# Deformable convolution block: the evacuation moves to ScalarE, the residual is added by a transfer

### Which function is being tuned?

```python
def _L0_conv_ref(x, w_off, b_off, w_dcn, b_dcn):
    off = (sigmoid(conv2d(x, w_off, b_off, 1, 1)) - 0.5) * 2.0    # two offsets per channel and pixel
    ...                                                            # bilinear sample of x at (pixel - offset)
    sampled = v00*(1-wy)*(1-wx) + v01*(1-wy)*wx + v10*wy*(1-wx) + v11*wy*wx
    return conv2d(sampled, w_dcn, b_dcn, 1, 1)

def _L1_conv_ref(x, w1, b1, w2, b2):
    pooled = x.mean(axis=(2, 3))
    hdn = relu(pooled @ w1 + b1)
    kernels = (hdn @ w2 + b2)              # a 3x3 depthwise kernel for each image and channel
    return depthwise_conv(x, kernels)

x = x + _L0_conv_ref(_gn(x), w_off, b_off, w_dcn, b_dcn)     # called y below
x = x + _L1_conv_ref(_gn(x), w1, b1, w2, b2)
```

### What was edited?

DVE no longer evacuates `dc`. ACT does it, chunk e = i-4 first thing in step i, with bias and sum but without the residual. When both halves are done, POOL issues a DMA that adds the residual to the ring slot in place (`accum_op=ALU.add`), and `y_square` on ACT, later in the same step, waits for that DMA. The transfers of `residual` leave SP. As the sum of y now lacks x, the mean of y is put together from it and the mean of x (`my`, and `xdev`, `pooled_x` with one more small product in `hidden`). Two memsets clear ring pads in the beginning, which the adding DMA would otherwise read unset.

```diff
-            def residual(n):                                       # on SP
-                b, j = divmod(n, CHUNKS)
-                k = y_at(n)
-                wait(sp, dw_mm, Q * (n - YS + 1))
-                if n >= YS:
-                    sp.wait_ge(y_sh[(n - YS) % HS], ring(n - YS, HS, h_dmas))
-                sp.dma_start(yr[:, k:k + NB], xr[b, j]).then_inc(r_in[n % YS], 16)
...
+            def evacuate(n):                                       # on ACT
+                b, j = divmod(n, CHUNKS)
+                k = y_at(n)
+                wait(act, dw_mm, Q * (n - YS + 1))
+                if n >= YS:
+                    act.wait_ge(y_sh[(n - YS) % HS], ring(n - YS, HS, h_dmas))
+                for q in range(Q):
+                    act.wait_ge(dcn_mm, Q * n + q + 1)
+                    nc.scalar.activation(yr[:, k:k + NB, q, 1:PAIRS + 1],
+                                         dc[:, q, 0:NB * PAIRS].rearrange("p (k w) -> p k w", w=PAIRS),
+                                         ACT.Identity, bias=db[b % 2][:, q:q + 1],
+                                         accum_out=ys1[b % 2][:, q, j:j + 1]).then_inc(y_done, 1)
...
             def y_square(n):
-                act.wait_ge(y_done, Q * (n + 1))
+                act.wait_ge(r_in[n % YS], ring(n, YS, r_dmas))
...
             for i in range(TOTAL):                                 # ACT's steps
                 c, e = i - DW_STEP, i - DCN_STEP - 1
+                if e >= 0:
+                    evacuate(e)
...
+            evacuate(LAST - 3)
+            finish_both(TAIL)
             y_square(LAST - 3)
-            finish_both(TAIL)
+            evacuate(LAST - 2)
+            finish_both(TAIL + 1)
             y_square(LAST - 2)
-            finish_both(TAIL + 1)
             finish_both(TAIL + 2)
+            evacuate(LAST - 1)
+            evacuate(LAST)
             y_square(LAST - 1)
             y_square(LAST)
             y_totals(B - 1)
...
-            def evacuate(n):                                       # on DVE
...
-                    nc.vector.scalar_tensor_tensor(
-                        out=y, in0=dc[:, q, 0:NB * PAIRS].rearrange("p (k w) -> p k w", w=PAIRS),
-                        scalar=db[b % 2][:, q:q + 1], in1=y, op0=ALU.add, op1=ALU.add,
-                        accum_out=ys1[b % 2][:, q, j:j + 1]).then_inc(y_done, 1)
...
-            for i in range(TOTAL - 1):
+            for i in range(TOTAL):
                 select(i)
                 blend(i)
-                if 0 <= i - DCN_STEP:
-                    evacuate(i - DCN_STEP)
...
                 tt(rx[:], xn[:, V_EPS], half[:], ALU.pow).then_inc(x_step, 1)
-                pool.wait_ge(x_step, at + 6)
+                tt(xdev[b % 2][:], xn[:, 0:1], mean, ALU.subtract).then_inc(x_step, 1)
+                pool.wait_ge(x_step, at + 7)
...
+            def add_residual(n):                                   # on POOL, first thing in step n + 4
+                b, j = divmod(n, CHUNKS)
+                k = y_at(n)
+                pool.wait_ge(y_done, Q * (n + 1))
+                pool.dma_start(yr[:, k:k + NB], xr[b, j], accum_op=ALU.add).then_inc(r_in[n % YS], 16)
...
+            nc.gpsimd.memset(yr[:].rearrange("p k q w -> p (k q w)")[:, STILES * SW:STAGED * Q * PW], 0.0).then_inc(cleared, 1)
+            nc.gpsimd.memset(yr[:, STAGED:, :, 0:PW:PW - 1].rearrange("p k q e -> p (k q) e"), 0.0).then_inc(cleared, 1)
```

More of the change, by code:

```diff
@@ L60 @@
 BANDS = [(g, o) for o in range(2) for g in range(G) if 0 <= g - o <= 2]
-LOADED, LOADED_LATE = 16 * 6, 16 * 4
-X_STEPS, Y_STEPS = 6, 10
+LOADED, LOADED_LATE = 16 * 6, 16 * 5
+X_STEPS, Y_STEPS = 7, 11
 LERPS = 7
@@ L88 @@
 EDGES = 4
+STAGED = -(-STILES * SW // (Q * PW))
 def y_rows(b):
@@ L111, with block_kernel @@
 SMALL = small_order()
-def block_kernel(nc, x, planes, w_off, b_off, w_dcn, b_dcn, w1, b1, w2, b2, consts, xr, w_edge, pivots, out):
+def block_kernel(nc, x, planes, w_off, b_off, w_dcn, b_dcn, w1, b1, w2, b2, consts, xr, w_edge, pivots, w1x, out):
     with ExitStack() as ctx:
@@ L176, in block_kernel @@
         pooled = sb("pooled", [P, Q])
+        pooled_x = sb("pooled_x", [P, 1])
+        xdev = [sb(f"xdev{s}", [P, 1]) for s in range(2)]
+        my = sb("my", [P, 1])
+        w1xr = sb("w1xr", [P, P])
         hid = sb("hid", [P, 2])
@@ L368, in _ @@
                     x_load(i + 2)
-                if 0 <= i - DCN_STEP:
-                    residual(i - DCN_STEP)
                 if b + 1 < B and o < STILES:
@@ L374, in _ @@
             y_shift(TAIL + 2)
-            residual(LAST - 2)
             store(TAIL - 1)
-            residual(LAST - 1)
             y_shift(TAIL + 3)
@@ L380, in _ @@
             s_shift(LAST)
-            residual(LAST)
             for n in range(TAIL + 4, TOTAL - CHUNKS):
@@ L513, in hidden @@
             def hidden(b):
-                pe.wait_ge(y_step, Y_STEPS * b + 7)
+                pe.wait_ge(y_step, Y_STEPS * b + 8)
                 if b == 0:
@@ L518, in hidden @@
                 for q in range(Q):
-                    last = nc.tensor.matmul(sm[:, C_HID:C_HID + 1], w1r[:, q], pooled[:, q:q + 1],
-                                            start=q == 0, stop=q == Q - 1)
-                last.then_inc(small, 1)
+                    nc.tensor.matmul(sm[:, C_HID:C_HID + 1], w1r[:, q], pooled[:, q:q + 1], start=q == 0, stop=False)
+                nc.tensor.matmul(sm[:, C_HID:C_HID + 1], w1xr[:], pooled_x[:], start=False, stop=True)\
+                    .then_inc(small, 1)
             def taps(b):
@@ L538, in y_bias @@
                 last.then_inc(small, 1)
-            pe.wait_ge(cleared, 3)
+            pe.wait_ge(cleared, 5)
             pe.wait_ge(first_in[STILES - 3], 16)
@@ L740, in _ @@
                     wait(act, o_done, Q * CHUNKS * (b - 1))
-                    read("wb", b - 1, wb[:], sm[:, C_WB:C_WB + Q], bias=mvy[:, 0:1])
+                    read("wb", b - 1, wb[:], sm[:, C_WB:C_WB + Q], bias=my[:])
                     act.wait_ge(small_rd, SMALL["wb", b - 1] + 1)
@@ L779, in _ @@
             act.wait_ge(o_done, Q * CHUNKS * (B - 1))
-            read("wb", B - 1, wb[:], sm[:, C_WB:C_WB + Q], bias=mvy[:, 0:1])
+            read("wb", B - 1, wb[:], sm[:, C_WB:C_WB + Q], bias=my[:])
             act.wait_ge(small_rd, SMALL["wb", B - 1] + 1)
@@ L826, in blend @@
                     .then_inc(sampled, 1)
-            def evacuate(n):
[L829 to L836, removed]
-                    nc.vector.scalar_tensor_tensor(
-                        out=y, in0=dc[:, q, 0:NB * PAIRS].rearrange("p (k w) -> p k w", w=PAIRS),
-                        scalar=db[b % 2][:, q:q + 1], in1=y, op0=ALU.add, op1=ALU.add,
-                        accum_out=ys1[b % 2][:, q, j:j + 1]).then_inc(y_done, 1)
-            dve.wait_ge(cleared, 3)
+            dve.wait_ge(cleared, 5)
             dve.wait_ge(piv, 1)
@@ L952, in y_norm @@
                 pool.wait_ge(small_rd, SMALL["ym", b] + 1)
-                tt(yn[:, M_REL], mvy[:, 0:1], nmx[b % 2][:], ALU.add).then_inc(y_step, 1)
-                pool.wait_ge(y_step, at + 1)
-                tt(yn[:, M_SQ], yn[:, M_REL], yn[:, M_REL], ALU.mult).then_inc(y_step, 1)
+                tt(my[:], mvy[:, 0:1], mx[b % 2][:], ALU.add).then_inc(y_step, 1)
+                tt(yn[:, M_SQ], mvy[:, 0:1], mvy[:, 0:1], ALU.mult).then_inc(y_step, 1)
                 pool.wait_ge(y_step, at + 2)
@@ L964, in y_norm @@
                 ts(pooled[:], pooled[:], ry[:], None, ALU.mult).then_inc(y_step, 1)
-                ts(my_neg[:], mvy[:, 0:1], -1.0, None, ALU.mult)
+                ts(pooled_x[:], xdev[b % 2][:], ry[:], float(Q), ALU.mult, ALU.mult).then_inc(y_step, 1)
+                ts(my_neg[:], my[:], -1.0, None, ALU.mult)
             def set_y_pads(b):
@@ L974, in set_y_pads @@
                        zero[:, 0:2 * Q * (k1 - k0)].rearrange("p (k e) -> p k e", e=2),
-                       mvy[:, 0:1], None, ALU.add).then_inc(y_row, 1)
+                       my[:], None, ALU.add).then_inc(y_row, 1)
                 wait(pool, e_in[b % 2], 16 * EDGES * (b // 2))
-                ts(ypad[b % 2][:].rearrange("p q w -> p (q w)"), zero[:, 0:Q * PW], mvy[:, 0:1], None,
+                ts(ypad[b % 2][:].rearrange("p q w -> p (q w)"), zero[:, 0:Q * PW], my[:], None,
                    ALU.add).then_inc(y_row, 1)
@@ L996, in y_weights @@
                 tt(tap[:], tapr[:], b2r[:], ALU.add).then_inc(y_step, 1)
-                pool.wait_ge(y_step, at + 8)
+                pool.wait_ge(y_step, at + 9)
                 ts(tap[:], tap[:], ry[:], None, ALU.mult).then_inc(y_step, 1)
-                pool.wait_ge(y_step, at + 9)
+                pool.wait_ge(y_step, at + 10)
                 tt(tap[:], tap[:], kc[:, K_CEN], ALU.add).then_inc(y_step, 1)
-                pool.wait_ge(y_step, at + 10)
+                pool.wait_ge(y_step, at + 11)
                 if b >= 2:
@@ L1014, in _ @@
             ts(npiv[:], pv[:], -1.0, None, ALU.mult).then_inc(piv, 1)
```

(9 more changed lines are left out.)

### What did one profiled run look like?

How to read it: one execution, slowest core, us unless ns; L and a number is a source line. 1 busy time by engine, 2 the same in 40 slices (tenths; PEclk the granted TensorE clock), 3 DMA queues, 4 the chain that set the end, 5 groups by cost and what they waited for, 6 DMA issues and landing times.

```text
span 1535.2 us, 28782 instructions
## 1 busy us (share of the span) xinstructions
PE 1479.6 (96%) x11468; PEld 626.7 (41%) x11468; DVE 1360.4 (89%) x1268; ACT 1050.5 (68%) x1586; POOL 349.5 (23%) x359
## 2 busy tenths in 40 slices
PE   5879889999999999999999999999999999999998
PEld 2323334444444444444444444444444444444443
DVE  5999999999998999899998999989999899989930
ACT  6767567766686767786677757777668776656533
POOL 5000603115031420405021060311403142040010
PEclk9889999999999999999999999999999999999999
DMA  7555546766776658765767657676677675756468
GB/s 260 151 174 177 145 151 198 200 201 204 227 233 203 207 174 254 211 218 174 220 218 228 199 178 233 202 229 192 193 230 229 206 212 159 212 166 200 138 173 260
DMA packets 226870, 308.60 MB, mean 201 GB/s; under 512 B 17201, under 2 KB 169137, under 8 KB 226737
## 3 DMA queue, kind: packets, MB, share of 16 engines
q1 hardware_dynamic: 225184, 305.22, 65.1%
q0 software_dynamic: 1552, 1.55, 0.3%
HBM read 190.28 MB, written 38.14 MB: 149 GB/s over the span
## 4 chain that ended last, share of the span: by engine, by line
PE 81%; DVE 15%; issue 1%; DMA 1%; ACT 1%; SPq 0%; POOL 0%; DVEq 0%; ACTq 0%; POOLq 0%
PE z L403 40%; PE dc L443 23%; PE dw L476 14%; DVE nb L794 3%; PE z L476 2%; DVE nb L814 2%; DVE nb L816 2%; DVE nb L811 2%; DVE xv L801 1%; DVE yr L837 1%; DVE nb L820 1%; DVE nb L818 1%; DVE nb L802 1%; PE sm L526 1%; DMA yh<-yr 1%
## 5 line engine op out<-in xcount | busy, mean ns | idle before, releaser
L403 PE MATMUL z<-xv,wos 128*64 128x384 f32 x4608 | 762.7, 487 | 6.4 <-DMA xv<-in_x 6.4
L403 PEld LDWEIGHTS z<-xv,wos 128*64 128x64 f32 x4608 | 328.2, 136 | 424.7 <-issue 417.6
L443 PE MATMUL dc<-sr,wds 128*32 128x384 f32 x2304 | 426.0, 515 | 27.8 <-DVE yr L837 27.0
L443 PE MATMUL dc<-sh,wds 128*32 128x384 f32 x2304 | 426.0, 515 | 0.0
L794 DVE COPY_PREDICATED nb<-mu,xv 128x2280 f32<-128x2280 uint16 x96 | 268.8, 2800 | 17.8 <-ACT mu L616 17.8
L609 ACT ACTIVATE du<-z,ob 128x768 f32<-128x768 f32 x96 | 86.4, 900 | 239.6 <-PE z L403 236.3
L443 PEld LDWEIGHTS dc<-sr,wds 128*32 128x32 f32 x2304 | 133.9, 109 | 271.1 <-issue 271.0
L476 PE MATMUL dw<-yh,wy 128*64 128x388 f32 x616 | 229.6, 494 | 0.0
L476 PE MATMUL dw<-yr,wy 128*64 128x388 f32 x616 | 229.6, 494 | 0.0
L630 ACT ACTIVATE nb<-xv 128x2292 f32<-128x2292 f32 x96 | 203.1, 2115 | 11.0 <-DVE sr L825 9.7
L816 DVE TENSOR_TENSOR nb<-nb,xv 128x1536 f32<-128x1536 f32 x96 | 169.8, 1768 | 3.3
(11 more groups left out here) (122 smaller groups left out, 1576.5 us busy)
## 6 DMA issues: line engine op xcount, KB each, us to landing
xv<-in_x SPq DMA_DIRECT2D x272, 384.0 KB, 4.6
yr<-in_xr SPq DMA_DIRECT2D x96, 392.0 KB, 6.5
out<-ot SPq DMA_DIRECT2D x96, 388.0 KB, 5.7
yh<-yr SPq DMA_DIRECT2D x178, 196.0 KB, 5.3
st<-in_planes SPq DMA_DIRECT2D x56, 576.0 KB, 8.0
sh<-sr SPq DMA_DIRECT2D x160, 194.0 KB, 2.8
sh<-sr SPq DMA_DIRECT2D x32, 145.5 KB, 2.5
yr<-in_planes SPq DMA_DIRECT2D x8, 576.0 KB, 9.5
```

Source lines behind the costliest of these rows:

```text
L403: last = nc.tensor.matmul(acc[m], weights[:, kx, :], view[:, :, kx:kx + W], start=kx == 0, stop=kx == 2)
L443: last = nc.tensor.matmul(dc[m, q, 0:NB * PAIRS], weights[:, kx, q], view[:, :, cols], start=first, stop=final)
```

### What were the times without the change?

| | |
|---|---|
| time, median of 3 runs | 1537.81 us (1537.19 to 1538.82) |
| span of the profiled execution, first to last instruction | 1535.2 us; no other time of this execution is on record |
| PE busy | 1479.6 us, 96% of the span |
| DVE busy | 1360.4 us, 89% |
| ACT busy | 1050.5 us, 68% |
| POOL busy | 349.5 us, 23% |
| DMA engines, mean busy share of queue q1 | 65.1% |
| mean granted clock of PE | 0.990 |

### Faster or slower?

About level: a run takes 0.23% less time than it did.

| | before | after |
|---|---|---|
| time, median | 1537.18 us (12 runs, 1536.2 to 1538.82) | 1533.59 us (12 runs, 1532.06 to 1535.63) |
| ratio | | 0.9977, 95% interval 0.9968 to 0.9985 |
| span of the profiled execution | 1535.2 us | 1533.7 us |

The account below looks back on a forecast made before the run. The prediction took DVE to bound the kernel until about step 19 and PE from there on. Its terms summed as 1537.8 - 22 + 1 + 7 = 1524 us, range 1513 to 1541 us.

Parts of the forecast that it names:

- the first stretch: Steps before about step 19, where DVE bounds the kernel: moving evacuation off DVE was to gain 22 us.
- the start: Ahead of the first weights: one more small POOL operation was to cost about 1 us.
- the tail: End of the kernel: the last squares of y must wait for the adding transfer, taken as 7 us with its issue.
- the gain ahead of the tail: Everything before the tail: 22 us gained in the first stretch less 1 us at the start, 21 us.
- The first term: First stretch: some 16 steps have an evacuation but no depthwise work, so DVE gives back 16 x 1.15 = 18 us.
- The second term: First stretch: PE's `deform` stops waiting for DVE's step end; 4 us on top, with its 27.0 us of waits as cap.
- The long stretch: From about step 19 on, where PE is the bound: taking evacuation from DVE was to gain nothing.
- The loop on ACT: ACT's work in every step: with an 11 us landing, some 80 steps last 1.2 us longer each, about 1620 us.

### Why was the prediction wrong?

The sum was: 22 us gained in the first stretch, 1 us lost at the start, 7 us lost in the tail, so 14 us gained. Measured: 3.6. **The step that failed is the gain ahead of the tail.** It was put at 22 - 1 = 21 us; with the change for all images but the last, which leaves the tail as it was, the kernel gained 11.5 us. The tail took back 7.9 us of these (11.5 against 3.6) where 7 were forecast. So some 9.5 of the 10.4 us that are missing were missing before the tail began. As for the measured outcome, the main cause of the small gain is that the last image pays about 8 of the 11.5 us: done in the old way the kernel took 1525.9 us, in the new way 1533.6.

**The tail, forecast at 7 us, costs 7 to 8 in the runs and 9.5 in the profiled execution.** The mechanism was foreseen: the squares of the last chunk wait for its adding transfer. That the number came out near is in part luck, as it was one price, and the real one is the sum of several, not all of them losses. The direct price is 5.0 us (0.7 to 5.7 us from the last `dc` matmul to the squares), less than the 7 taken. That it was the tail's only price was wrong. PE stands idle during the transfer, 1479.4 to 1484.3 us, its granted clock falls to 0.50, 1.2 of 2.4 GHz, and the depthwise matmuls ahead of the hidden product, on which the chain then hangs, take 5.37 us where the next ones take 2.76: 2.6 us. With seven products of unused result in that gap the clock stayed at 1.00, this stretch went from 8.9 to 6.3 us and the kernel from 1533.6 to 1531.5. The Trainium skill, "TensorE: Matmul & The Clock Gate", section "What's actually happening", says that a gate halves the array's clock after idleness; the trace agrees. A further 3.1 us went ahead of the last deformable convolution (39.3 us against 36.2): 1.6 us of it is a half-clock stretch in this execution, the slowest of twelve (0.58 granted in 1466 to 1470 us, where three kernels with the same new order in the tail have 1.00), 1.5 us is a longer pause of PE, 2.28 us instead of 0.74. The pause ends within 0.2 us of the landing of a small transfer, the last of those with samples of chunk 95 (`fe<-sr`, 24 KB). It takes 2.2 us before and with image 7 as before, and 4.3 to 5.4 us in the four traces with image 7 changed, in which the adding transfer of chunk 93 was issued up to 2 us ahead of it. No run took that one adding transfer away by itself. Behind the hidden product 1.3 us come back (39.8 us against 41.1). With only image 7 done the new way the kernel took 1545.1 us, 8.2 us more than before. That the adding transfer of the last chunk is the largest part is shown by leaving it out: 1528.3 us instead of 1533.6.

**The first stretch, forecast at 22 us, gave 13.2.** It was 18 us from DVE's lighter steps, 16 of 1.15 us, and 4 us for PE's freed wait on top. The first term was about right for a step, 1.13 us measured against 1.15, and wrong in the number of steps, 13 and not 16: DVE's lead is 13.8 us at step 16, 14.6 without the late start, and PE is only 12.4 us ahead at step 19. In between PE becomes the bound (it is busy for 20.00 of 20 us in 260 to 280 us), and it is held once at the first image's end. There the small operations of the norm run on POOL while DVE is busy. In the timeline after, one of them takes 2.69 us:

```profile
244.65 2.69 POOL L954 TENSOR_SCALAR pooled<-pooled,ry 128x2 f32<-128x2 f32 x1
```

It starts and ends within 0.3 us of DVE's instruction of 2.78 us at 244.41. The same instruction in the tail, with DVE idle, takes 0.31:

```profile
1487.18 0.31 POOL L954 TENSOR_SCALAR pooled<-pooled,ry 128x2 f32<-128x2 f32 x1
```

In the kernel before, it takes 2.98 us in the same step, and PE does not wait for it. Now PE is ahead and waits 3.5 us for the last of these operations, its clock is at 0.50 in 250 to 254 us, and the next 48 matmuls of the offsets take 10.0 us instead of 8.0. The long POOL operation agrees with the Trainium skill, "SBUF — State Buffer", section "Who interferes with whom": a VectorE instruction with two inputs in SBUF contends with a GpSimd instruction that reads SBUF. The second term was a misreading: PE's 27 us of waits were called a cap of which a part could be had on top. But PE waited because DVE was the bound; freed from the evacuation it still waits, in 60 to 290 us 3.6 us for `xv` loads and 5.7 us for something that the profile does not name. With the change for the first image only and PE's old wait put back by hand, PE waited 17.0 us again and the kernel lost only 2.0 us (1525.2 against 1523.2). The twelve steps of DVE without their evacuation were together 11.6 us shorter than before with that wait, and 13.9 without it, which is just DVE's own saving (12 x 1.15 us). So the 4 us on top of it were not there to be had.

**The start, forecast at 1 us,** cost 0.8 us (the offsets of step 0 begin on PE at 24.43 instead of 23.60 us).

**The long stretch, forecast to be unchanged,** lost 1.4 us over steps 19 to 95: one more small product at each image's end, 0.22 us in the chain, six times, makes 1.3 us. This term was not in the sum.

**The loop on ACT,** the way to a slower kernel with a landing of 11 us, did not come about: the median landing is 4.9 us and PE is busy for 40.00 of 40 us in 320 to 360 us, after step 19.

Put right, the sum is 0.8 us late, 14.6 gained by step 16, 1.4 lost up to step 19, 1.4 in the long stretch, 9.5 in the tail: 1.5 us for the two profiled executions, whose spans differ by 1.5. Without the 1.6 us of half-clock stretch that no other trace shows it is 3.1; the medians differ by 3.6.

### What carries over to other kernels?

Price a change separately for each stage with its own bound, the tail included: here the same edit is worth 14.2 us if made for the first image alone and costs 8.2 us if made for the last alone. Where an engine waits for the bottleneck, its waits are not a gain in reserve: count only what the bottleneck gives back. Here 17 us of such waits, put back, cost 2 us. A new latency on the tail's chain costs more than itself when TensorE has nothing else to do, as its clock falls and the next matmuls pay: here 2.6 us on top of 5.0. And before a trace is taken as the measure of a few microseconds, see where its own time lies among all executions.

### What had not been expected of the hardware

The adding transfers take more time of the DMA engines than the plain ones, though they land sooner. Queue q1 fell from 305.22 to 266.68 MB and from 65.1% to 58.3% of the engines' time: 38.5 MB were 6.8 points. Queue q0 rose by 38.6 MB and from 0.3% to 15.9%: 15.6 points, 2.3 times as much for the same bytes, if the rest of q1 is taken as unchanged. The median landing went from 6.5 us through the shared queue q1 to 4.9 us through q0. Here the engines had the room (their share in 320 to 360 us rose from 0.62 to 0.74).
